# DLRM interaction tower on one core: two more fields found by matmul for tiles 2 and 3, two product banks, tile 1 moved by engines, the last tile in halves

## The chip, the cores and the metric

The kernel runs on one core of one Trainium2 chip. The metric is the device time of one execution in microseconds (us); the lower, the better. Engines are named as the profile names them: PE is TensorE (PEld its weight loads), DVE VectorE, ACT ScalarE, POOL GpSimd, SP SyncE, which only issues transfers (DMAs).

## The reference

For each of 512 samples, 26 sparse fields are looked up in 26 tables (1,000 to 125,000 rows of 128 fp32). With the dense vector they make 27 vectors of 128; all 351 products of two different vectors are taken, and a perceptron of three layers follows:

```
e = stack([tbl_0[ids[:, 0]], ..., tbl_25[ids[:, 25]]], axis=1)         # 512 x 26 x 128
combined = concatenate([dense[:, None, :], e], axis=1)                 # 512 x 27 x 128
z = einsum('bfd,bgd->bfg', combined, combined)[:, iu, ju]              # the 351 pairs f < g
h = concatenate([dense, z, dense], axis=1)                             # 512 x 607
h = maximum(h @ W_top1 + b_top1, 0)                                    # 512
h = maximum(h @ W_top2 + b_top2, 0)                                    # 256
y = h @ W_top3                                                         # 512 x 1
```

## The kernel before, in words

The order of the work is written out by hand, one list for each engine, with semaphores between them. The 512 samples are four tiles (t = 0 to 3) of 128.

**Fields by table.** Seven fields (`ONEHOT`) have small tables. SP loads each whole (`load_table`, L201), ACT and DVE split it into a high and a low part (`high` L548, `low` L666), a matmul spreads the field's ids over partitions (`spread_ids`), DVE and ACT compare them with row numbers, which gives a one-hot matrix (L658, L503, L508), and PE multiplies the parts by it (`look_up`, L346) for all 512 samples at once. ACT copies what is found into `CT` (`rows_found`), which holds for each sample its 27 vectors as columns.

**Fields by gather.** The other 19 fields are gathered by POOL with one indirect DMA for each tile and field (L270), 76 in all, in the order tile by tile and group by group (`GROUPS`, six groups a tile). PE transposes a group (`transposes`, L324) into `pT[0]` or `pT[1]` by turns, and DVE (even groups) or ACT (odd groups) copies it into `CT` (`evacuate_group`). A transposition waits for its gathers and for the copy of the group two before it.

**Products.** `products(t)` runs when all of a tile's `CT` is filled: two sets (`product_set`, L366) of 64 samples, each sample one matmul of its 32 columns by its 27 columns, which the profile shows as two. Each set fills one of four PSUM banks (`GRAM_BANKS`). ACT copies half the columns (`base_columns`), then DVE merges the rest under a mask (`merge`, L616); the result is in `MG`. It has to move to other partitions, into `Z`. For tiles 0 and 1 SP does it with 16 DMAs a tile (`BY_DMA = 2`, L243). For tiles 2 and 3 DVE and ACT each do half with small copies (`move`, `move_merged`), set by set, 8 copies for each set and engine (ACT L485, DVE L607 or L603).

**Layers.** `layer1` is 4 blocks of a dense part (`layer1_dense`, L371, `w1s` by `xT`) and 4 chunks of pairs (`layer1_pairs`, L381, which wait for `Z`); `hidden1` on DVE and ACT adds bias and ReLU, then `layer2` (L394), `hidden2`, `layer3` (L402) and `result` (L640). In the list of PE (L439 to L480) tile 0's and tile 1's layers lie between the transpositions of tile 2, `layer1(2)` between those of tile 3, and `layer2(2)` and `layer3(2)` behind `products(3)`. The tail is the dense part, the pairs, and layers 2 and 3 of tile 3, then one DMA out.

## Time and profile before

| what | us |
|---|---|
| device time, three runs | 127.47, 124.95, 127.33 (median 127.33) |
| the profiled execution's own time | 124.36 |
| its span in the profile | 122.6 |
| busy in the span: PE, PEld, DVE, ACT, POOL | 96.2, 78.1, 62.3, 57.5, 74.3 |
| mean granted TensorE clock, as a share of full speed | 0.916 |

The span runs from the first to the last instruction; 1.8 us of the own time lie outside it. All times in the rows below count from the span's start. A group's rows are runs of like instructions, merged: a start, a length, and how many. The granted clock is 1.00 at 2.4 GHz and 0.50 at 1.2 GHz.

### The profile page before, as it was taken

What the parts mean: (1) busy time and instruction counts of PE and PEld (TensorE: products, weight loads), DVE (VectorE), ACT (ScalarE), POOL (GpSimd) and SP (SyncE); (2) the same over time, 40 slices, a digit from 0 to 9 for tenths busy, and PEclk for the clock granted to TensorE, in tenths of its full rate; (3) what the DMA queues carried; (4) which work ended last, traced back from release to release, by engine and by line L of the source; (5) the groups of instructions that cost most, each with busy time, mean ns of one, the idle gap of its engine ahead of it and who ended that gap; (6) DMA issues with size and microseconds to landing.
All of it is one profiled execution on the core that took longest, in us unless ns stands there. A gap on an engine that the chain in (4) does not pass through costs nothing.

```text
span 122.6 us, 3516 instructions
## 1 busy us (share of the span) xinstructions
PE 96.2 (78%) x1480; PEld 78.1 (64%) x1480; DVE 62.3 (51%) x121; ACT 57.5 (47%) x104; POOL 74.3 (61%) x87
## 2 busy tenths in 40 slices
PE   4959999999999876439669877996343985699793
PEld 4637677686688565318659737875333984596790
DVE  5889999999999801610171050112168133155211
ACT  4497999799899221620110510232179024166121
POOL 4678787777877877878787777778787840000000
PEclk9999999999999999955579999999997699559999
DMA  3999999785494221323222331212121210000000
GB/s 56 232 237 223 215 201 178 197 224 140 121 319 96 64 71 48 79 65 85 70 70 67 78 78 46 64 43 68 44 70 43 70 43 0 5 5 0 0 0 1
DMA packets 8571, 11.39 MB, mean 93 GB/s; under 512 B 4096, under 2 KB 5888, under 8 KB 8544
## 3 DMA queue, kind: packets, MB, share of 16 engines
q1 hardware_dynamic: 6124, 6.19, 21.6%
q0 software_dynamic: 2432, 4.99, 15.6%
q8 instruction: 11, 0.18, 0.6%
q14 instruction: 4, 0.03, 0.1%
HBM read 10.70 MB, written 0.00 MB: 87 GB/s over the span
## 4 chain that ended last, share of the span: by engine, by line
PE 31%; POOL 30%; issue 16%; SPq 8%; ACT 6%; DMA 5%; DVE 3%; POOLq 0%
POOL rows L270 30%; PE pS L366 10%; PE pS L381 9%; SPq L243 8%; PE pS L394 6%; ACT Z L485 3%; PE pT L324 2%; DMA rows<-in_tbl_dram,ids_sb 2%; DMA ids_sb<-in_ids_dram 2%; ACT CT L485 2%; PE pT L381 1%; DMA Z<-MG 1%; PE pS L371 1%; DVE Z L603 1%; PE pS L402 1%
## 5 line engine op out<-in xcount | busy, mean ns | idle before, releaser
L270 POOL DMA_INDIRECT rows<-in_tbl_dram,ids_sb x76 | 73.0, 961 | 24.3 <-issue 22.2
L658 DVE TENSOR_TENSOR onehot<-row_f,pS 125x1536 fp32r<-125x1536 f32 x14 | 23.9, 1746 | 0.6 <-PE pS L333 0.6
L366 PE MATMUL pS<-CT 128*32 128x27 f32 x1024 | 15.4, 212 | 9.2 <-issue 5.2
L381 PE MATMUL pS<-Z,w1z 128*128 128x128 f32 x112 | 16.5, 294 | 7.1 <-ACT Z L485 3.7
L366 PEld LDWEIGHTS pS<-CT 128*32 128x32 f32 x1024 | 13.5, 128 | 12.0 <-issue 9.9
L381 PEld LDWEIGHTS pS<-Z,w1z 128*128 128x128 f32 x112 | 14.9, 207 | 7.9 <-DVE Z L607 3.8
L346 PE MATMUL pS<-onehot,high 125*128 125x512 f32 x56 | 16.0, 432 | 0.4 <-ACT high L485 0.4
L616 DVE COPY_PREDICATED MG<-mask,pS 128x208 f32<-128x208 int32 x8 | 3.0, 381 | 25.9 <-ACT MG L485 23.1
L324 PE MATMUL pT<-ident,rows 128*128 128x128 f32 x76 | 12.5, 291 | 3.9 <-DVE CT L603 2.5
L346 PE MATMUL pS<-onehot,low 125*128 125x512 f32 x56 | 14.0, 393 | 0.0
L485 ACT COPY CT<-pT 128x512 f32<-128x512 f32 (+1 forms) x12 | 11.1, 926 | 5.8 <-PE pT L324 5.8
L346 PEld LDWEIGHTS pS<-onehot,high 125*128 125x128 f32 x56 | 11.0, 208 | 3.3 <-ACT high L485 0.8
L324 PEld LDWEIGHTS pT<-ident,rows 128*128 128x128 f32 x76 | 8.5, 145 | 7.2 <-issue 4.2
L529 ACT ACTIVATE h<-pS,b_sb 128x128 f32<-128x128 f32 x7 | 2.2, 364 | 23.0 <-PE pS L381 18.8
L485 ACT COPY MG<-pS 128x224 f32<-128x224 f32 x8 | 2.8, 345 | 21.0 <-PE pS L366 21.0
L603 DVE COPY CT<-pT 128x384 f32<-128x384 f32 (+2 forms) x12 | 10.0, 833 | 4.7 <-PE pT L324 4.6
L346 PEld LDWEIGHTS pS<-onehot,low 125*128 125x128 f32 x56 | 10.4, 188 | 2.4 <-DVE low L666 0.2
L666 DVE TENSOR_TENSOR low<-tab,high 125x256 fp32r<-125x256 f32 x28 | 10.0, 417 | 0.4 <-ACT high L485 0.4
L394 PE MATMUL pS<-h,w_sb 128*128 128x128 f32 x64 | 9.4, 307 | 0.8 <-ACT h L529 0.8
L394 PEld LDWEIGHTS pS<-h,w_sb 128*128 128x128 f32 x64 | 8.7, 218 | 1.3 <-issue 0.8
L503 ACT ACTIVATE away<-pS,row_f 125x512 f32<-125x512 f32 x14 | 8.8, 682 | 1.5 <-PE pS L336 1.5
L485 ACT COPY CT<-pS 128x512 f32<-128x512 f32 x7 | 7.5, 1073 | 3.4 <-PE pS L346 2.8
(47 smaller groups left out, 83.6 us busy)
## 6 DMA issues: line engine op xcount, KB each, us to landing
tab<-in_tbl_dram SPq DMA_DIRECT2D x7, 480.0 KB
rows<-in_tbl_dram,ids_sb POOLq DMA_INDIRECT x76, 2.8
w1x<-in_W_top_dram SPq DMA_DIRECT2D x2, 256.0 KB, 6.2
w_sb<-in_W_top_dram SPq DMA_DIRECT2D x1, 512.0 KB, 10.6
Z<-MG SPq DMA_DIRECT2D x24, 16.0 KB
w1z<-in_W_top_dram SPq DMA_DIRECT2D x14, 26.0 KB
dense_sb<-in_r_dense_output_dram SPq DMA_DIRECT2D x1, 256.0 KB, 4.6
w1z<-in_W_top_dram SPq DMA_DIRECT2D x16, 4.0 KB
```

The lines of the kernel that those rows point to most:

```text
L243: sp.dma_start(Z[t % 2][PAD * j:PAD * (j + 1), s, 0:n, :], MG[t % 2][PAD * s:PAD * (s + 1), KZ * j:KZ * j + n, :]).then_inc(z_in[t], 16)
L270: pool.indirect_dma_start(out=rows[t % 2][:, PLACE[f], :], out_offset=None, in_=tables[f - 1][:, :], in_offset=bass.IndirectOffsetOnAxis(a ...
L324: last = nc.tensor.transpose(pT[i % 2][:, n, :], rows[t % 2][:, PLACE[f], :], ident[:, :])
L346: last = nc.tensor.matmul(pF[i % 2], part[:, i % 2, k * DIM:(k + 1) * DIM], onehot[:, i % 2, k, :], start=(part is high and k == 0), stop= ...
L366: last = nc.tensor.matmul(gram_bank(t, r)[PAD * s:PAD * (s + 1), :, q], sample, sample[:, 0:FIELDS], start=True, stop=True)
L381: last = nc.tensor.matmul(layer1_block(t, m), w1z[:, k, m * P:(m + 1) * P], Z[t % 2][:, :, k, :], start=False, stop=(k == KZ - 1))
L394: last = nc.tensor.matmul(pH[m][:, 2, :], w2_sb[:, k, m * P:(m + 1) * P], h1[t % 2][:, k, :], start=(k == 0), stop=(k == M1 - 1))
L485: return nc.scalar.copy(dst, src)
L503: last = nc.scalar.activation(away[:, a, :], pJ[i % 2][0:PT, :], ACT.Abs, bias=rows_of(i)[:, k:k + 1], scale=-1.0)
L603: return nc.vector.tensor_copy(dst, src)
L658: nc.vector.tensor_tensor(onehot[:, i % 2, ks, :], rows_of(i)[:, ks, None].to_broadcast(shape), pI[i % 2][0:PT, None, :].to_broadcast(shap ...
L666: last = nc.vector.tensor_tensor(low[:, i % 2, cols], tab[:, i % TABS, cols], high[:, i % 2, cols].bitcast(fp32), ALU.subtract)
```

## The change

1. **Fields 12 and 21.** For tiles 2 and 3 they are no longer gathered (72 indirect DMAs instead of 76); tiles 0 and 1 still gather them. Their tables of 1,250 rows are loaded by SP behind all pieces of `w1`, ahead of `w1x` and `w2`. Two more matmuls of 256 columns spread their ids ahead of the last early look-up. DVE makes the whole one-hot of each (`late_one_hot`, two instructions of 1,280 elements), ACT and DVE split the tables (10 chunks each), PE does 10 high and 10 low matmuls of 256 columns for each field (`look_up_late`), and ACT copies what is found (`late_rows_found`).
2. **Two product banks** instead of four. The look-ups of the late fields and layer 1 of the last tile use the banks set free.
3. **Tile 1 is moved by DVE and ACT**, and only tile 0 by DMA. For tiles 1 and 2 the move comes once for both sets, in 8 copies of 128 (or 64) elements on each engine instead of 16 of half the size.
4. **The order.** `layer2(0)` comes ahead of the first two groups of tile 2; `layer2(2)` and `layer3(2)` come ahead of `products(3)`, between the transpositions of tile 3.
5. **The last tile.** The dense part of layer 1 lies between the two product sets; each set is copied, merged and moved before ACT and DVE turn to the next; 9 matmuls that nobody reads (`FILL`, 18 in the profile's count) stand ahead of the pairs.
6. `w1s` takes the place of `w1x[:, 0, :]`, and its sum on DVE comes later.

The diff, cut:

```diff
+LATE = [12, 21]
-BY_DMA = 2
-GRAM_BANKS = 4
+GRAM_BANKS = 2
+BY_DMA = 1
+FILL = 9
-        last_blocks = [pS[:, 0, 0:P], pT[0][:, 0, :], pS[:, 1, 0:P], pT[1][:, 0, :]]
+        last_blocks = [pS[:, i, 0:P] for i in (2, 4, 3, 5)]
...
+        def layer2_block(t, m):
+            return pT[m][:, 2, :] if t == TILES - 1 else pH[m][:, 2, :]
...
-                    for f in GROUPS[i]:
+                    for f in GROUPS_OF[t][i]:
...
-        def move_merged(copy, quadrants, t, r, done):
-            q0 = r * PER_SET
+        def moves_done(t):
+            return t + 1 - BY_DMA if t < TILES - 1 else TILES - 1 - BY_DMA + SETS
+
+        def move_merged(copy, quadrants, t, samples, done):
...
+            def spread_late_ids(j):
+                pe.wait_ge(away_ready, NOH)
+                column = pick[:, LATE[j] - 1:LATE[j]].to_broadcast([TABLES, PT])
+                nc.tensor.matmul(late_ids(j)[0:PT, :], column, idr[:, EARLY * P:BATCH], start=True, stop=True
+                                 ).then_inc(spread_late, 1)
+
+            def look_up_late(j):
+                i = NOH + j
+                n = KT[i]
+                pe.wait_ge(high_ready, i + 1)
+                def found_by(part, ks):
+                    for k in ks:
+                        last = nc.tensor.matmul(late_found(j), part[:, i % 2, k * DIM:(k + 1) * DIM], late_onehot(i)[:, k, :],
+                                                start=(part is high and k == 0), stop=(part is low and k == n - 1))
+                    return last
+                pe.wait_ge(onehot_ready, 2 * i + 2)
+                found_by(high, range(n))
+                pe.wait_ge(low_ready, i + 1)
+                found_by(low, range(n)).then_inc(found_ps, 1)
...
+            def late_one_hot(j):
+                i = NOH + j
+                dve.wait_ge(spread_late, NL)
+                dve.wait_ge(found_ps, i - 1)
+                half = KT[i] // 2
+                for ks in (slice(0, half), slice(half, KT[i])):
+                    shape = [PT, ks.stop - ks.start, LATE_BATCH]
+                    nc.vector.tensor_tensor(late_onehot(i)[:, ks, :], rows_of(i)[:, ks, None].to_broadcast(shape),
+                                            late_ids(j)[0:PT, None, :].to_broadcast(shape),
+                                            ALU.is_equal).then_inc(onehot_ready, 1)
...
             t = TILES - 1
-            pe.wait_ge(merged, SETS * t)
-            for m in range(M1):
-                layer1_dense(t, m)
+            pe.wait_ge(y_ready, t)
+            products(t, between=lambda: [layer1_dense(t, m) for m in range(M1)])
+            for _ in range(FILL):
+                nc.tensor.matmul(pT[0][:, 0, :], ident[:, :], ident[:, :], start=True, stop=True)
             for m in range(M1):
                 layer1_pairs(t, m)
...
-            base_columns(3, 0)
-            base_columns(3, 1)
-            move(3, 0)
-            hidden2(2)
-            t = TILES - 1
-            move(t, 1)
+            for r in range(SETS):
+                base_columns(3, r)
+                move(3, r, r)
```

How the lists of the engines change at three places (a row is a run of like instructions; L427 is the products' line after the change, L361 the transpositions', L410 the late look-ups', L432 and L442 layer 1's, L455 layer 2's, L463 layer 3's, L549 the matmuls that nobody reads).

PE around tile 1, from the products of tile 0 to the first block of layer 1, before:

```order
L366 MATMUL pS<-CT 32x27 x128
L324 MATMUL pT<-ident,rows 128x128 x19
L366 MATMUL pS<-CT 32x27 x128
L324 MATMUL pT<-ident,rows 128x128 x3
L371 MATMUL pS<-xT,w1s 128x128
```

The same stretch of PE after:

```order
L427 MATMUL pS<-CT 32x27 x128
L361 MATMUL pT<-ident,rows 128x128 x7
L410 MATMUL pS<-onehot,high 128x256 x10
L410 MATMUL pS<-onehot,low 128x256 x10
L361 MATMUL pT<-ident,rows 128x128 x12
L427 MATMUL pS<-CT 32x27 x128
L410 MATMUL pS<-onehot,high 128x256 x10
L410 MATMUL pS<-onehot,low 128x256 x10
L432 MATMUL pS<-xT,w1x 128x128
```

Forty matmuls of the two late look-ups have come in, and the first group of tile 2 has gone behind layer 2 of tile 0.

DVE in the same stretch (L603, after L688, copies groups; L616, after L701, merges; L769 makes the late one-hots; L738 splits a table; L796 sums `w1s`; L692 moves tile 1), before:

```order
L616 COPY_PREDICATED MG<-mask,pS 128x13x16 x2
L603 COPY CT<-pT 128x3x4x32
L603 COPY CT<-pT 128x4x4x32
L603 COPY CT<-pT 128x2x4x32
L616 COPY_PREDICATED MG<-mask,pS 128x13x16 x2
```

The same stretch of DVE after:

```order
L769 TENSOR_TENSOR onehot<-row_f,pS 125x1280 x2
L738 TENSOR_TENSOR low<-tab,high 125x320 x4
L701 COPY_PREDICATED MG<-mask,pS 128x13x16 x2
L688 COPY CT<-pT 128x3x4x32
L769 TENSOR_TENSOR onehot<-row_f,pS 125x1280 x2
L688 COPY CT<-pT 128x4x4x32
L688 COPY CT<-pT 128x2x4x32
L738 TENSOR_TENSOR low<-tab,high 125x320 x4
L796 TENSOR_TENSOR w1x<-w1x 128x512
L730 MEMSET CT 128x128x5
L701 COPY_PREDICATED MG<-mask,pS 128x13x16 x2
```

The second late one-hot now stands between the copies of tile 1's first and third group.

PE from the last products to the end, before:

```order
L366 MATMUL pS<-CT 32x27 x128
L394 MATMUL pS<-h_0,w_sb 128x128 x8
L402 MATMUL pS<-h,w_sb 1x128 x2
L371 MATMUL pS<-xT,w1s 128x128
L371 MATMUL pT<-xT,w1s 128x128
...
L381 MATMUL pT<-Z,w1z 128x128 x4
L394 MATMUL pS<-h_1,w_sb 128x128 x8
L402 MATMUL pS<-h,w_sb 1x128 x2
```

The same stretch of PE after:

```order
L427 MATMUL pS<-CT 32x27 x64
L432 MATMUL pS<-xT,w1x 128x128 x4
L427 MATMUL pS<-CT 32x27 x64
L549 MATMUL pT<-ident 128x128 x9
L442 MATMUL pS<-Z,w1z 128x128 x16
L455 MATMUL pT<-h_1,w_sb 128x128 x8
L463 MATMUL pT<-h,w_sb 1x128 x2
```

Layers 2 and 3 of tile 2 have left the stretch, and the dense part stands between the sets.

## Rows read from the trace of the kernel before

**Rows 1.** The page: the chain that ended last, and the instruction queue.

```profile
PE 31%; POOL 30%; issue 16%; SPq 8%; ACT 6%; DMA 5%; DVE 3%; POOLq 0%
...
q8 instruction: 11, 0.18, 0.6%
```

**Rows 2.** Timeline of POOL, its last gather: start, length, engine, line, operation, count.

```profile
98.67 0.94 POOL L270 DMA_INDIRECT rows<-in_tbl_dram,ids_sb  x1 [0.30 <-issue]
```

**Rows 3.** The gathers' tile, last line of the view.

```profile
DMA to landing us min/median/max: 2.4/2.8/6.5
```

**Rows 4.** Timeline of PE up to tile 3; in brackets idle before, and releaser.

```profile
40.23 2.07 PE L346 MATMUL pS<-onehot,low 125*128 125x512 f32 x8
...
55.25 3.26 PE L366 MATMUL pS<-CT 128*32 128x27 f32 x162 [0.77 <-ACT CT L485]
...
63.49 1.16 PE L381 MATMUL pS<-Z,w1z 128*128 128x128 f32 x8 [1.02 <-DMA Z<-MG]
...
67.84 0.60 PE L324 MATMUL pT<-ident,rows 128*128 128x128 f32 x4
68.98 2.02 PE L394 MATMUL pS<-h,w_sb 128*128 128x128 f32 x16 [0.54 <-ACT h L529]
...
74.35 1.16 PE L381 MATMUL pS<-Z,w1z 128*128 128x128 f32 x8 [1.65 <-DMA Z<-MG]
...
82.39 0.66 PE L324 MATMUL pT<-ident,rows 128*128 128x128 f32 x4
...
87.79 1.39 PE L366 MATMUL pS<-CT 128*32 128x27 f32 x111 [1.84 <-issue]
...
93.97 2.05 PE L381 MATMUL pS<-Z,w1z 128*128 128x128 f32 x8 [3.66 <-ACT Z L485]
...
99.76 1.04 PE L324 MATMUL pT<-ident,rows 128*128 128x128 f32 x8
```

**Rows 5.** Timeline of SP's queue: the moves of `Z` of tiles 0 and 1.

```profile
49.25 23.92 SPq L243 DMA_DIRECT2D Z<-MG  x32
```

**Rows 6.** Groups of instructions by line and form: busy, mean ns | idle before, releasers.

```profile
L270 POOL DMA_INDIRECT rows<-in_tbl_dram,ids_sb x76 | 73.0, 961 | 24.3 <-issue 22.2 <-DMA ids_sb<-in_ids_dram 1.4 <-PE pT L324 0.6
L658 DVE TENSOR_TENSOR onehot<-row_f,pS 125x1536 fp32r<-125x1536 f32 x14 | 23.9, 1746 | 0.6 <-PE pS L333 0.6
...
L485 ACT COPY CT<-pT 128x512 f32<-128x512 f32 x8 | 8.6, 1075 | 1.9 <-PE pT L324 1.9
...
L485 ACT COPY Z<-MG 27x64 f32<-27x64 f32 x24 | 5.8, 241 | 0.3
...
L616 DVE COPY_PREDICATED MG<-mask,pS 128x208 f32<-128x208 int32 x8 | 3.0, 381 | 25.9 <-ACT MG L485 23.1 <-issue 2.8
...
L485 ACT COPY Z<-MG 27x32 f32<-27x32 f32 x8 | 1.7, 213 | 0.1
```

**Rows 7.** Windows: length, then PE, PEld, DVE, ACT, POOL busy; granted clock; DMA.

```profile
55.30:61.20 5.90, 4.96 (x257) 4.47 (x257) 0.38 (x1) 0.34 (x1) 4.40 (x5) 0.50 0.31 78
...
83.90:89.10 5.20, 3.16 (x256) 2.73 (x256) 0.38 (x1) 0.34 (x1) 3.98 (x5) 1.00 0.21 58
94.00:97.00 3.00, 3.00 (x14) 3.00 (x15) 0.63 (x1) 0.91 (x1) 2.39 (x3) 0.50 0.24 70
```

**Rows 8.** Timeline of PE from tile 3's last transpositions.

```profile
101.63 0.85 PE L324 MATMUL pT<-ident,rows 128*128 128x128 f32 x4 [0.83 <-DVE CT L603]
103.35 2.71 PE L366 MATMUL pS<-CT 128*32 128x27 f32 x208 [0.88 <-ACT CT L485]
107.36 0.86 PE L366 MATMUL pS<-CT 128*32 128x27 f32 x48 [1.29 <-issue]
108.15 3.27 PE L394 MATMUL pS<-h,w_sb 128*128 128x128 f32 x16
...
114.09 1.16 PE L381 MATMUL pS<-Z,w1z 128*128 128x128 f32 x8 [0.75 <-DVE Z L603]
```

**Rows 9.** Timeline of ACT: the base columns of tile 3's second set.

```profile
108.29 0.34 ACT L485 COPY MG<-pS 128x224 f32<-128x224 f32 x1 [2.90 <-PE pS L366]
```

More of the change, by code:

```diff
@@ L35 @@
 GATHERED = [f for group in GROUPS for f in group]
+GROUPS_OF = [[[f for f in group if t < EARLY or f not in LATE] for group in GROUPS] for t in range(TILES)]
 PLACE = {f: n for n, f in enumerate(GATHERED)}
@@ L143, in dlrm_tower @@
         idt_in = sem("idt_in")
-        tab_in = [sem(f"tab_in{i}") for i in range(NOH)]
+        tab_in = [sem(f"tab_in{i}") for i in range(NOH + NL)]
         dense_in = sem("dense_in")
@@ L226, in _ @@
             each = -(-len(pieces) // (NOH - TABS))
-            for i in range(TABS, NOH):
+            for i in range(TABS, NOH + NL):
                 load_table(i)
@@ L317, in transposes @@
             def transposes(t, i):
-                pe.wait_ge(gathered[t % 2][i], 16 * len(GROUPS[i]) * (t // 2 + 1))
+                pe.wait_ge(gathered[t % 2][i], 16 * sum(len(GROUPS_OF[u][i]) for u in range(t % 2, t + 1, 2)))
                 if i >= 2:
@@ L420, in _ @@
                     transposes(0, g)
+                if i == NOH - 1:
+                    for j in range(NL):
+                        spread_late_ids(j)
                 look_up(i)
@@ L423, in _, with products @@
                     spread_ids(i + 2)
-            def products(t):
+            def products(t, between=None):
                 pe.wait_ge(ct_pad, t + 1)
@@ L430, in products @@
                     product_set(t, r)
+                    if between and r == 0:
+                        between()
             def layer1(t):
@@ L540, in _, with high_part @@
             act.wait_ge(row_f_ready, len(kinds))
-            for i in range(NOH):
-                if i == 0:
-                    one_hot(i)
+            def high_part(i):
                 act.wait_ge(tab_in[i], 32)
@@ L548, in _, with late_rows_found @@
                 copy(high[:, i % 2, 0:n], tab[:, i % TABS, 0:n]).then_inc(high_ready, 1)
+            def late_rows_found(j):
+                act.wait_ge(found_ps, NOH + j + 1)
+                copy(all_columns(LATE[j], EARLY), by_quadrant(late_found(j))).then_inc(late_ready, 1)
+            for i in range(NOH):
+                if i == 0:
+                    one_hot(i)
+                high_part(i)
                 if i == 0:
@@ L616, in merge, with move @@
                 nc.vector.copy_predicated(merged_columns(t, r, SHIFT), keep, gram_bank(t, r)[:, 0:SHIFT, :]).then_inc(merged, 1)
-            def move(t, r):
-                dve.wait_ge(merged, SETS * t + r + 1)
-                dve.wait_ge(h1_ps, 2 * (t - 1))
-                move_merged(copy if t == TILES - 1 else copy_one_port, BY_ENGINE[1], t, r, z_dve)
+            def move(t, first, last):
+                dve.wait_ge(merged, SETS * t + last + 1)
+                if t >= 2:
+                    dve.wait_ge(h1_ps, 2 * (t - 1))
+                move_merged(copy if t == TILES - 1 else copy_one_port, BY_ENGINE[1], t,
+                            slice(first * PER_SET, (last + 1) * PER_SET), z_dve)
             def hidden1(t):
@@ L639, in result, with low_part @@
                 dve.wait_ge(y_ps, t + 1)
-                nc.vector.tensor_copy(y[:, t * P:(t + 1) * P], pY).then_inc(y_ready, 1)
+                nc.vector.tensor_copy(y[:, t * P:(t + 1) * P], layer3_row(t)).then_inc(y_ready, 1)
             def pad(t):
                 nc.vector.memset(CT[:, t * P:(t + 1) * P, FIELDS:PAD], 0.0).then_inc(ct_pad, 1)
+            def low_part(i):
+                dve.wait_ge(tab_in[i], 32)
+                dve.wait_ge(high_ready, i + 1)
+                n = KT[i] * DIM // LOW_PARTS
+                for part in range(LOW_PARTS):
+                    cols = slice(part * n, (part + 1) * n)
+                    last = nc.vector.tensor_tensor(low[:, i % 2, cols], tab[:, i % TABS, cols],
+                                                   high[:, i % 2, cols].bitcast(fp32), ALU.subtract)
+                last.then_inc(low_ready, 1)
             dve.wait_ge(row_i_ready, len(kinds))
@@ L660, in _ @@
                                             ALU.is_equal).then_inc(onehot_ready, 1)
-                dve.wait_ge(tab_in[i], 32)
-                dve.wait_ge(high_ready, i + 1)
-                n = KT[i] * DIM // LOW_PARTS
-                for part in range(LOW_PARTS):
-                    cols = slice(part * n, (part + 1) * n)
-                    last = nc.vector.tensor_tensor(low[:, i % 2, cols], tab[:, i % TABS, cols],
-                                                   high[:, i % 2, cols].bitcast(fp32), ALU.subtract)
-                last.then_inc(low_ready, 1)
+                low_part(i)
                 for g in FIRST_GROUPS.get(i, ()):
```

169 lines of the change are left out of this document (102 added, 67 removed).

## The prediction

> **What bounds the kernel now.** I read the chain that ended last first, then the timeline of PE, then the windows with the granted clock, and POOL's timeline. The chain gives PE 31% and POOL 30% of the span [rows 1]. POOL's share is its row of gathers up to tile 1: 76 gathers took 73.0 us and 22.2 us of issue between them, 1.25 us each [rows 6]. The reader should then see that POOL does not set the end. Its last gather starts at 98.67 [rows 2] and lands by the median of 2.8 us [rows 3] at about 101.5. Its group is the second half of the four transpositions that start at 101.63, at about 102.05, and these had waited for a copy on DVE [rows 8]. From tile 1 on the bound is PE's own list and the waits between PE, ACT and DVE: for Z by DMA at 63.49 and at 74.35, for Z by engines at 93.97 (3.66 us), for the copies ahead of each product stage (0.77 and 0.88), and the tail behind the last products [rows 4, 8].
>
> Two things make PE slower than its list. In its product stages it stands still with nothing to wait for, 1.84 us in tile 2 and 1.29 in tile 3 [rows 4, 8]. And its clock is granted at 0.50 for all of tile 1's products and for 94 to 97, where it had idled 3.66 us before, against 1.00 in tile 2's products [rows 4, 7]. Layer 1 took 4.35 us in tile 0 (63.49 to 67.84) and 5.79 in tile 2 (93.97 to 99.76), so that low stretch cost 1.4 [rows 4]. The products of a tile took 5.2 us at the high level and 5.9 at the low one [rows 7].
>
> **The change part by part.** All of it is laid along PE's list, in the span's times.
>
> *Up to tile 1's products.* Two spreads of 256 columns come ahead of the last early look-up, at most 0.26 us each, since 8 matmuls of 512 columns take 2.07 [rows 4]: +0.4 for the products of tile 0, no less than 0.26 if columns alone count. Each late look-up is 20 matmuls of 256 columns, a form the trace does not have. Its ends are half the pace of 512 columns, 2.6 us, and the whole pace, 5.2; I take 2.6, as half the columns stream. The first fills a place where PE idled for copies and gathers. What is late there is DVE: its second late one-hot, 2 x 1.746 x 1280/1536 = 2.9 us [rows 6], stands ahead of the copy of the third group, which the fifth group's transposition waits for. Tile 0's merges, done by 49.25 before, as SP's moves show [rows 5], are done by about 49.6. DVE then copies the first group (0.9) to 50.5, makes the one-hot to 53.4 and copies the third (1.0) to 54.4; a copy of four fields takes 1.1 on ACT [rows 6], and I put DVE's a little below. The last transposition starts near 54.7 and the products 1.3 behind it, as in tile 3 (102.05 to 103.35): 56.0 against 55.25, +0.75. The two late tables (1.3 MB) stand ahead of w1x and w2 on SP's queue; these are needed only from 57 on, and I cost that at nothing. If the second late table itself landed after 47, ACT, whose second high part stands ahead of the base columns, would hold up all of tile 1, by up to 3 us.
>
> *Tile 1's products to tile 2's.* The products take 5.2 to 5.9 us, I take 5.5: done at 61.5. The second late look-up makes it 64.1. Z of tile 0 by DMA came at 63.49 and comes 0.4 later with its merge, so this look-up is nearly covered by that wait, and layer 1 of tile 0 starts at 64.2: +0.7. Without the cover the look-up would cost its whole 2.6. Layer 1 of tile 1 had waited for its DMA until 74.35. Now DVE and ACT move tile 1 right behind its merge, 2.3 us (below), by 64.5, so this wait of 1.65 goes. What is late next is PE's own list, with 7 transpositions (0.9) ahead of layer 3 of tile 0: 74.15, or -0.2. Of the four transpositions at 82.39 one is gone and one lies in layer 3's wait; the products of tile 2, from 84.0 [rows 7], start at 83.6: -0.4. Two banks instead of four cost nothing: the merge that a set waits for is that of the tile before.
>
> *Tile 2.* Its move was 16 copies on each engine, 0.24 us each on ACT, 3.9 in all. Now it is 8, of which six have 128 elements. From 32 to 64 elements a copy grows by 28 ns [rows 6]; two more such steps make 0.30 us, with 0.24 below and the double, 0.48, above: 6 x 0.30 + 2 x 0.24 = 2.3 (1.9 to 3.4). It begins 0.15 later against the products, since it waits for both merges. Layer 1 starts at 92.45: -1.5. The wait is then some 2.3 us instead of 3.66, and I take the clock to stay at 1.00, so that layer 1 takes 4.35, done at 96.8: -2.95. Here layers 2 and 3 of tile 2 come in: hidden 1 takes 1.1 (67.84 to 68.98), layer 2 another 2.0 [rows 4], four transpositions 0.6, ACT's copy of them 1.1, the last group, its copy and the start 1.5. The products of tile 3 start at 103.15, only 0.2 earlier than before: the gain up to here goes into layers 2 and 3 of tile 2, and is paid back behind the products. The four gathers that go bring POOL's end 4 x 1.25 = 5.0 us forward; in this trace PE would need none of it.
>
> *The tail.* From the start of the products to the pairs it was 10.74 us (103.35 to 114.09) [rows 8]: products 4.8, layers 2 and 3 of tile 2, of which 3.27 for layer 2 at the low clock, and moves. After, it is 64 samples, the dense part, 64 samples. Layer 1 is 40 matmuls in 4.35 us, 0.11 each; the dense part has 8: 0.9. PE's standstill ended 4.0 us behind the start, and 48 matmuls of 0.86 us followed. Now the dense part lies ahead of it and some 116 matmuls follow, so the second set is done between 4.8 (all at the high level) and 6.4 us (all at the low one) behind the start. I take 5.3. Then ACT's base columns start 0.14 later and take 0.34 [rows 9], the merge 0.4, eight copies of 0.24 2.0, hand-overs 0.2: the pairs start 8.35 behind the products: -2.4. The first set's move of 2.0 us lies beside the dense part and the second set; if the second set came sooner, ACT would be the bound, at 7.9. The 18 matmuls that nobody reads, 2.0 us, end inside the last move. From the pairs to the end nothing changes: 122.6 - 114.1 = 8.5.
>
> The standstill is weighed against a rule. The instruction queue moved 0.18 MB in 11 packets [rows 1], 16 KB each, and the two standstills lie where the instructions are shortest; I read them as instructions that come too late. The Trainium skill's page "Runtime: NRT & Kernel Launch", section "Instruction fetch mechanics", says that blocks of 16 KiB, 256 instructions, are fetched and that the cost of crossing a boundary is mostly hidden. The size agrees with the row, the hiding does not (1.84 and 1.29 us). By the page's rule the last products would be done some 0.5 us sooner and the sum be that much lower.
>
> **The sum.** -0.2 up to the last products and -2.4 behind them make -2.6: span 120.0, own time 124.36 - 2.6 = 121.8. The median of the runs shown is 2.97 above the profiled execution. Taken along whole, it makes 124.7. What is in it no view shows. If it lies in late gathers or in more stretches at the low clock, the change is less open to both: POOL ends 5 us sooner, and PE idles less. So I take a gain of 3.3 on the median: 124.0.
>
> **The rivals.**
> (a) *The low clock stays.* The wait ahead of layer 1 of tile 2 still lets it fall (1.4 us), tile 1's products run low (0.4), and the late look-up behind them too (0.5). Gain 0.3; median 127.0. For it: 2.3 us of idle are left of the 3.66 after which it fell; against it: after 1.65 of idle, at 74.35, eight matmuls took the same 1.16 as at 63.49 [rows 4].
> (b) *The gathers do set the end.* Then all of their 5.0 us show, and 2.4 of the tail: own time 117.0, median 119.9. For it: POOL's 30% of the chain; against it: the last landing at 101.5, and PE later.
> (c) *Slower: the tail falls to the low clock.* The place is the last pairs and layer 2, the price 3.7 for the pairs (their 3.7 us doubled) and 1.2 for layer 2 (3.27 against 2.02): +4.9 - 2.6, own time 126.7, median 129.6. It decides from the point where the clock is at 0.50 when the pairs start and stays there. For it: layer 2 behind these very products took 3.27; against it: the matmuls put in ahead of the pairs.
> (d) *The halves don't overlap.* The second set comes late behind a longer standstill, at 7 us, and the pairs start 10 us behind the products. Gain 0.9; median 126.4.
>
> **How the numbers follow.** The forecast has 0.50, (a) 0.22, (b) 0.08, (c) 0.08, (d) 0.12. Two per cent of the median are 2.55 us, about what a measurement of this kernel can tell from no change. The forecast's own spread is 0.8 from the look-up's pace, the level in tile 1's products and the second set, and 1.5 from how the runs stand to the profile; four fifths of it lie over 2%. With (b), and a little of (a) and (d), faster is 0.55; slower is (c), 0.08; the same is 0.37. The range of 120.8 to 127.7 leaves out most of (b) and (c).
>
> **What would show it.** Right: tile 1's products near 56; layer 1 of tile 0 near 64, with the late look-up ending there; PE's wait for Z of tile 2 near 2.3 us, and the clock at 1.00 behind it; the last products near 103; the pairs 8.4 us later; POOL's last gather near 93.7, and nobody waiting for it. Wrong: last products well before 102 (then ACT's copies or the gathers weigh otherwise), or eight matmuls of the last pairs over 1.2 us.

## The result, and the profile after

The kernel after took 128.91 us (median of 4 runs, 128.37 to 129.92), the kernel before 126.14 on the same chip (4 runs, 123.56 to 127.47). The ratio is 1.038, with a 95% interval of 1.023 to 1.054: slower. Ratios, here and below, are taken from those runs of each kernel that lie within 1.5% of its fastest, so that a ratio can differ from that of the medians. The forecast was 124.0 with a range up to 127.7, so both its sign and its range missed. The profiled execution of after took 129.29 us over a span of 127.5, 4.9 us more than the profiled one of before; by the ratio it would be 4.8. So the two traces can be laid side by side, and the difference is to be found in them.

Every time below is from a span's start. The stages are named by what PE starts: P0 to P3 are the products of tiles 0 to 3, L(0) and L(2) the pairs of layer 1 of tiles 0 and 2, "pairs" those of tile 3. All are read from the timelines of PE. Of the kernel before they are the rows in [rows 4] and [rows 8].

| | P0 | P1 | L(0) | P2 | L(2) | P3 | pairs | span |
|---|---|---|---|---|---|---|---|---|
| before | 43.4 | 55.3 | 63.5 | 84.0 | 94.0 | 103.4 | 114.1 | 122.6 |
| forecast | 43.8 | 56.0 | 64.2 | 83.6 | 92.5 | 103.2 | 111.5 | 120.0 |
| after | 47.6 | 61.1 | 70.8 | 89.4 | 98.1 | 111.2 | 119.1 | 127.5 |

Against the forecast, the way to P0 took 3.8 us more, P0 to P1 1.3 more, P1 to L(0) 1.5 more, L(0) to P2 0.7 less, L(2) to P3 2.4 more and the tail 0.4 less. These and two remainders (-0.2 from P2 to L(2), -0.1 behind the pairs) make the 7.5 us, but for rounding.

**The front.** The timeline of PE of after, from the last early look-up to the first block of layer 1 (it answers to the first rows of [rows 4]):

```profile
41.33 2.03 PE L383 MATMUL pS<-onehot,low 125*128 125x512 f32 x8
47.60 3.15 PE L427 MATMUL pS<-CT 128*32 128x27 f32 x182 [4.24 <-ACT CT L558]
51.37 1.28 PE L427 MATMUL pS<-CT 128*32 128x27 f32 x74 [0.61 <-issue]
...
53.99 2.46 PE L410 MATMUL pS<-onehot,high 125*128 125x256 f32 x10
56.27 1.37 PE L410 MATMUL pS<-onehot,low 125*128 125x256 f32 x10
...
61.08 1.21 PE L427 MATMUL pS<-CT 128*32 128x27 f32 x103 [0.89 <-ACT CT L558]
...
65.23 1.44 PE L427 MATMUL pS<-CT 128*32 128x27 f32 x117 [1.57 <-issue]
66.60 2.50 PE L410 MATMUL pS<-onehot,high 125*128 125x256 f32 x10
68.90 1.81 PE L410 MATMUL pS<-onehot,low 125*128 125x256 f32 x10
...
70.77 1.06 PE L442 MATMUL pS<-Z,w1z 128*128 128x128 f32 x8
```

PE's look-ups ended about 43.3, and the products then waited 4.24 us for a copy of ACT. The timeline of ACT says what that copy stood behind:

```profile
45.35 1.26 ACT L558 CAST high<-tab 125x1280 fp32r<-125x1280 f32 x1 [4.81 <-DMA tab<-in_tbl_dram]
46.52 1.04 ACT L558 COPY CT<-pS 128x512 f32<-128x512 f32 x1
47.69 1.26 ACT L558 CAST high<-tab 125x1280 fp32r<-125x1280 f32 x1
```

The chain of waits gives the transfer itself, and SP's timeline what was issued around it:

```profile
32.79 12.54 DMA tab<-in_tbl_dram
```

```profile
32.41 1.76 SPq L240 DMA_DIRECT2D tab<-in_tbl_dram  x4
...
35.56 3.45 SPq L268 DMA_DIRECT2D b_sb<-in_b_top_dram  x1
39.06 6.35 SPq L269 DMA_DIRECT2D b_sb<-in_b_top_dram  x1
```

The first late table's high part does not concern tile 0. But it stands in ACT's list ahead of the copy of the rows that the last early look-up found, and the last piece of its table took 12.54 us to land. The windows of after show the DMA engines busy all that time (before, the same two windows had a share of 0.59 and 0.20):

```profile
36.00:40.00 4.00, 4.00 (x21) 3.06 (x20) 4.00 (x6) 3.97 (x6) 3.09 (x4) 1.00 0.99 207
40.00:44.00 4.00, 3.36 (x15) 2.37 (x13) 3.90 (x9) 0.54 (x2) 3.08 (x4) 1.00 1.03 281
```

Behind its wait of 4.24 us PE ran tile 0's products with a granted clock of 0.50 (in before, where the wait was 1.10, it was 1.00), and so the first half of the late look-up, 2.46 us for the 1.37 of the second. The window of tile 0's products:

```profile
47.60:52.60 5.00, 4.38 (x257) 4.09 (x257) 1.20 (x4) 1.61 (x2) 3.78 (x5) 0.50 0.25 66
```

**Tile 2.** PE's timeline, which answers to the last rows of [rows 4], the move on ACT, and the clock in the windows of tile 1's products, of layer 1 and of the tail:

```profile
98.12 2.05 PE L442 MATMUL pS<-Z,w1z 128*128 128x128 f32 x8 [2.18 <-ACT Z L558]
...
105.28 0.49 PE L361 MATMUL pT<-ident,rows 128*128 128x128 f32 x3
```

```profile
95.64 2.33 ACT L558 COPY Z<-MG 27x128 f32<-27x128 f32 x8 [0.45 <-DVE MG L701]
```

```profile
61.10:66.70 5.60, 3.42 (x257) 2.96 (x257) 2.38 (x6) 0.35 (x1) 4.38 (x5) 0.99 0.31 75
...
98.10:105.20 7.10, 7.08 (x38) 7.10 (x39) 1.26 (x3) 0.97 (x1) 0.00 (x0) 0.58 0.01 2
111.10:119.10 8.00, 6.11 (x282) 5.64 (x283) 3.67 (x18) 4.44 (x18) 0.00 (x0) 1.00 0.01 4
```

The move and the wait came as forecast. The clock behind the wait did not: a mean of 0.58 over layer 1, which took 7.16 us for 4.35.

**The tail.** PE from the last products (answers to [rows 8]) and POOL's last gather ([rows 2]):

```profile
111.18 1.28 PE L427 MATMUL pS<-CT 128*32 128x27 f32 x128 [0.91 <-ACT CT L558]
112.39 1.16 PE L432 MATMUL pS<-xT,w1x 128*128 128x128 f32 x8
...
114.66 1.21 PE L427 MATMUL pS<-CT 128*32 128x27 f32 x118 [0.87 <-issue]
115.79 1.38 PE L549 MATMUL pT<-ident 128*128 128x128 f32 x10
118.11 1.16 PE L549 MATMUL pT<-ident 128*128 128x128 f32 x8 [0.94 <-issue]
119.11 3.74 PE L442 MATMUL pS<-Z,w1z 128*128 128x128 f32 x32
```

```profile
93.64 0.94 POOL L304 DMA_INDIRECT rows<-in_tbl_dram,ids_sb  x1 [0.30 <-issue]
```

The pairs follow the products by 7.93 us, for 10.74 before. The tail gained what was forecast. No row of PE waits for a gather from P2 on.

### The profile page after: what moved, and what is told of

Its sections match the earlier page's. It is cut to its first block, busy times and chain, and to the rows that moved or that the text cites. A ratio compares the mean times of both kernels' runs of the same rounds, so it can differ in the third digit from the quotient of the medians.

```text
span 127.5 us, 3641 instructions
## 1 busy us (share of the span) xinstructions
PE 103.6 (81%) x1536; PEld 86.6 (68%) x1536; DVE 71.7 (56%) x134; ACT 62.2 (49%) x108; POOL 70.6 (55%) x84
## 4 chain that ended last, share of the span: by engine, by line
PE 57%; DMA 14%; issue 11%; ACT 6%; SPq 6%; DVE 4%; ACTq 0%
PE pS L442 13%; PE pS L427 11%; DMA tab<-in_tbl_dram 10%; PE pS L383 7%; PE pS L410 6%; PE pT L361 5%; PE pS L455 5%; DMA dense_sb<-in_r_dense_output_dram 4%; SPq L251 3%; PE pS L432 3%; ACT CT L558 3%; PE pT L549 2%; ACT Z L558 2%; PE pT L455 1%; SPq L240 1%
## 5 line engine op out<-in xcount | busy, mean ns | idle before, releaser
L304 POOL DMA_INDIRECT rows<-in_tbl_dram,ids_sb x72 | 69.2, 961 | 23.0 <-issue 21.6
L427 PE MATMUL pS<-CT 128*32 128x27 f32 x1024 | 14.3, 205 | 12.3 <-ACT CT L558 6.9
L427 PEld LDWEIGHTS pS<-CT 128*32 128x32 f32 x1024 | 12.5, 120 | 14.8 <-issue 9.6
L442 PE MATMUL pS<-Z,w1z 128*128 128x128 f32 x128 | 19.0, 303 | 2.2 <-ACT Z L558 2.2
L442 PEld LDWEIGHTS pS<-Z,w1z 128*128 128x128 f32 x128 | 17.9, 218 | 2.3 <-DVE Z L692 2.3
L738 DVE TENSOR_TENSOR low<-tab,high 125x256 fp32r<-125x256 f32 (+1 forms) x36 | 13.4, 434 | 1.9 <-ACT high L558 1.9
L701 DVE COPY_PREDICATED MG<-mask,pS 128x208 f32<-128x208 int32 x8 | 3.1, 383 | 19.1 <-ACT MG L558 19.1
L688 DVE COPY CT<-pT 128x384 f32<-128x384 f32 (+3 forms) x12 | 9.2, 766 | 7.4 <-PE pT L361 7.4
L361 PE MATMUL pT<-ident,rows 128*128 128x128 f32 x72 | 12.1, 294 | 1.3 <-DVE CT L688 0.8
L558 ACT CAST high<-tab 125x1024 fp32r<-125x1024 f32 (+1 forms) x9 | 9.9, 1102 | 5.8 <-DMA tab<-in_tbl_dram 5.7
L383 PEld LDWEIGHTS pS<-onehot,low 125*128 125x128 f32 x56 | 10.5, 187 | 2.6
L361 PEld LDWEIGHTS pT<-ident,rows 128*128 128x128 f32 x72 | 8.6, 149 | 4.0 <-issue 3.8
L558 ACT COPY CT<-pS 128x512 f32<-128x512 f32 (+1 forms) x9 | 8.7, 967 | 3.9 <-PE pS L410 2.8
L558 ACT COPY Z<-MG 27x64 f32<-27x64 f32 (+2 forms) x32 | 8.2, 258 | 2.2 <-DVE MG L701 1.9
```

The source lines that it names most:

```text
L304: pool.indirect_dma_start(out=rows[t % 2][:, PLACE[f], :], out_offset=None, in_=tables[f - 1][:, :], in_offset=bass.IndirectOffsetOnAxis(a ...
L361: last = nc.tensor.transpose(pT[i % 2][:, n, :], rows[t % 2][:, PLACE[f], :], ident[:, :])
L383: last = nc.tensor.matmul(pF[i % 2], part[:, i % 2, k * DIM:(k + 1) * DIM], onehot[:, i % 2, k, :], start=(part is high and k == 0), stop= ...
L427: last = nc.tensor.matmul(gram_bank(t, r)[PAD * s:PAD * (s + 1), :, q], sample, sample[:, 0:FIELDS], start=True, stop=True)
L442: last = nc.tensor.matmul(layer1_block(t, m), w1z[:, k, m * P:(m + 1) * P], Z[t % 2][:, :, k, :], start=False, stop=(k == KZ - 1))
L558: return nc.scalar.copy(dst, src)
```

## The experiments

Where no ratio is given, the median stands with its range. The kernel before was measured again beside each group of experiments, with medians of 126.81 (e1 to e4), 126.87 (e5 to e8), 126.91 (e9 to e12) and 126.55 (e13 and e14).

The milestones of a kernel come from one execution. How far that can be trusted, P0 shows: it was 47.2 to 49.6 in the three kernels that wait there for the late table (after, e4, e9), and 43.3 to 46.3 in the others. e4, e6 and e10 were profiled in the longest of their runs.

| | P0 | P1 | L(0) | P2 | L(2) | P3 | pairs | span |
|---|---|---|---|---|---|---|---|---|
| e1 | 44.6 | 58.3 | 68.3 | 87.0 | 96.0 | 108.5 | 116.6 | 125.0 |
| e2 | 45.5 | 57.6 | 68.6 | 87.3 | 96.8 | 109.5 | 117.8 | 126.1 |
| e3 | 43.6 | 56.9 | 62.9 | 81.5 | 90.2 | 104.3 | 112.2 | 120.7 |
| e4 | 49.6 | 63.1 | 73.0 | 91.7 | 100.0 | 110.1 | 120.9 | 129.4 |
| e5 | 44.4 | 58.0 | 64.5 | 84.1 | 95.2 | 108.0 | 115.7 | 124.1 |
| e6 | 43.5 | 56.7 | 63.2 | 81.8 | 90.4 | 104.5 | 113.2 | 123.3 |
| e7 | 43.9 | 55.2 | 63.9 | 84.4 | 93.3 | 105.1 | 112.5 | 121.0 |
| e8 | 44.2 | 58.8 | 65.8 | 84.4 | 92.2 | 104.0 | 112.4 | 120.7 |
| e9 | 47.2 | 61.8 | 71.9 | 90.6 | 99.0 | 112.0 | 120.2 | 128.6 |
| e10 | 46.3 | 59.1 | 66.8 | 86.9 | 95.7 | 105.8 | 116.9 | 125.6 |
| e11 | 44.5 | 55.0 | 63.8 | 84.9 | 93.4 | 103.6 | 112.6 | 121.0 |
| e12 | 44.8 | 57.5 | 66.3 | 87.1 | 96.3 | 106.5 | 116.8 | 125.3 |
| e13 | 43.3 | 56.4 | 62.7 | 83.0 | 92.1 | 104.0 | 111.6 | 120.0 |
| e14 | 44.7 | 58.1 | 67.8 | 86.4 | 95.2 | 108.2 | 116.2 | 124.5 |

### e1: the copy ahead of the late table's high part

```diff
+            rows_found(NOH - 1)
             high_part(NOH)
-            rows_found(NOH - 1)
```

> Only ACT's order changes: the copy of the last early look-up's rows into CT now comes ahead of the first late table's high part, which in the changed kernel waited for its table until 45.35. Theory 1 (the table's landing holds tile 0's products through ACT's queue): products of tile 0 start at 43.9 instead of 47.6, the first late look-up stays covered, and the span falls by 3 to 3.8 us, to about 124. Rival (the late tables hold the program in any case, through the first late look-up and the DVE's low part): the products of tile 0 start early, but tile 1's start no more than 1 us earlier than 61.1, and the span falls by less than 1.5 us.

ACT's timeline: the copy no longer waits for a table, and the wait for it has shrunk.

```profile
43.47 1.02 ACT L558 COPY CT<-pS 128x512 f32<-128x512 f32 x1 [2.87 <-PE pS L383]
45.11 1.26 ACT L558 CAST high<-tab 125x1280 fp32r<-125x1280 f32 x1 [0.62 <-DMA tab<-in_tbl_dram]
```

P0 came 3.05 us sooner, the span was 2.5 shorter. The runs had 126.99 us (123.56 to 129.22) against 126.81. One place in ACT's list cost 3 us of P0. Undoing it alone shows no gain over the kernel before: the medians are level, and the runs spread too far for more.

### e2: the first late table earlier on SP's queue

```diff
-            for i in range(TABS, NOH + NL):
+            for i in range(TABS, NOH):
                 load_table(i)
+                if i == NOH - 1:
+                    load_table(NOH)
                 load_pairs(pieces[(i - TABS) * each:(i - TABS + 1) * each])
+            load_table(NOH + 1)
```

> Only SP's order changes: the first late table is issued right behind the last early one, ahead of the last third of the pieces of w1, and waits for its slot there (free at about 25.5). Theory 1: the table lands by 36 to 39, ACT does not wait, products of tile 0 start at 43.9 and the span is about 124. Rival (the transfers are short of bandwidth, so the order does not matter much): it lands after 42 or another transfer (the last early table, w1x) becomes the late one, and the span falls by less than 1.5 us.

ACT's timeline: the first high part ran at 42.19 without a wait, but the second table was late instead:

```profile
48.09 1.26 ACT L561 CAST high<-tab 125x1280 fp32r<-125x1280 f32 x1 [2.69 <-DMA tab<-in_tbl_dram]
```

P0 is at 45.5, the runs at 127.37 (124.38 to 128.04). So the lateness went over to the other table. The order on ACT is the cheaper cure.

### e3: all of the change but the late fields

`LATE = []`, without the late one-hots, splits, look-ups and their waits: tiles 2 and 3 gather fields 12 and 21 again. Two banks, tile 1 by engines and the half-by-half tail stay.

> Fields 12 and 21 are gathered for all tiles again, with no late tables, one-hots or look-ups; all the rest of the change stays (two banks, tile 1 moved by engines, the new order, the last tile in halves). Theory 1: everything that made the changed kernel slower lies in the late fields, so this runs at 120 to 122.5 of span, faster than before. Rival 2 (the new order of layers and the low clock ahead of tile 2's layer 1 cost as much as the tail gives): the span is 123 or more, level with before.

It took 122.56 us (122.47 to 122.73), a ratio of 0.9756 (0.970 to 0.981): faster than before by 1.9 to 3.0%, and faster than after. The milestones lie within 2.3 us of the forecast's and the span within 0.7, and nearly all of the 6.8 us between it and after lies in P0 (4.0) and between P1 and L(0) (3.7), against 1.0 that it loses between L(2) and P3. PE's timeline shows that Z of tile 0 is there when the products end, without a wait:

```profile
61.04 1.56 PE L427 MATMUL pS<-CT 128*32 128x27 f32 x95 [1.32 <-issue]
...
62.85 1.06 PE L442 MATMUL pS<-Z,w1z 128*128 128x128 f32 x8
...
100.56 0.44 PE L361 MATMUL pT<-ident,rows 128*128 128x128 f32 x2 [0.49 <-DMA rows<-in_tbl_dram,ids_sb]
102.92 0.44 PE L361 MATMUL pT<-ident,rows 128*128 128x128 f32 x2 [1.92 <-DMA rows<-in_tbl_dram,ids_sb]
```

### e4: matmuls that nobody reads in the wait ahead of layer 1 of tile 2

```diff
+            for _ in range(WAIT_FILL):
+                nc.tensor.matmul(pS[:, 3, 0:P], ident[:, :], ident[:, :], start=True, stop=True)
```

> Ten matmuls that nobody reads (20 in the profile's count, 2.2 us at the high clock) fill PE's wait for tile 2's Z; nothing else changes. In the changed kernel layer 1 of tile 2 then took 7.2 us from 98.1 instead of 4.35, at the low clock. If the idle time there lets the clock fall, layer 1 takes 4.4 to 5 us and the span falls by 2 to 2.8 us, to about 125. If the clock falls for the products ahead of it, which are short matmuls with a standstill, it takes over 6 us still and the span is within 0.7 us of 127.5.

PE's timeline of e4, from layer 1 of tile 2 to the last products:

```profile
99.95 1.13 PE L443 MATMUL pS<-Z,w1z 128*128 128x128 f32 x8
...
104.27 0.49 PE L362 MATMUL pT<-ident,rows 128*128 128x128 f32 x3
...
113.77 0.30 PE L428 MATMUL pS<-CT 128*32 128x27 f32 x2 [2.38 <-issue]
114.00 2.08 PE L433 MATMUL pS<-xT,w1x 128*128 128x128 f32 x8
```

Layer 1 took 4.3 us with the clock at 1.00, as expected. But a standstill of 2.38 us came in the last products and then the dense part at the low level. From L(2) to the end it took 29.4 us, as after did. The runs had 128.52 us, ratio 1.021 (1.013 to 1.030), where after has 1.038 (1.023 to 1.054). The intervals overlap, and the profiled execution, 131.16 us, was the longest of five. So a gain of one or two us is neither shown nor excluded.

### e5 and e6: one late field; no unread matmuls

e5 is e1 with `LATE = [21]`; e6 is e3 with `FILL = 0`.

> Field 21 alone is looked up late for tiles 2 and 3, field 12 is gathered again; ACT copies the last early field's rows ahead of the late table's high part. So one late table, one-hot and look-up instead of two, the look-up lying between tile 1's transpositions where PE idles. Theory 1 (the second look-up, uncovered at 3.4 us, and the late table in ACT's queue made the change slower, while the gathers do bound the last tile once the rest is faster): layer 1 of tile 0 starts near 63, as in e3_gathered (62.9), the last products start near 102.3 instead of 104.3, since two gathers (2.5 us) are gone, and the span is 118 to 119.5. Rival (any late table costs the front of the program more than its gathers give): layer 1 of tile 0 starts at 65 or later and the span is 120.7 or more.

> e3_gathered without the 9 matmuls that nobody reads ahead of the last pairs. If they hold TensorE's clock up over the wait for Z, the pairs or layer 2 of tile 3 now run at the low clock for a part, and the span is 1 to 3 us longer than 120.7. If the clock does not fall in those 3 us anyway, the span is within 0.3 us of it.

e5 took 126.47 us, ratio 0.998 (0.990 to 1.005). L(0) is at 64.5, so the uncovered look-up is gone. But PE's timeline shows that tile 2's products then stood still twice, and L(2) came at 95.2:

```profile
87.80 2.04 PE L427 MATMUL pS<-CT 128*32 128x27 f32 x128 [2.20 <-issue]
91.53 0.32 PE L427 MATMUL pS<-CT 128*32 128x27 f32 x6 [1.69 <-issue]
```

In e6 the pairs took 5.44 us, for 3.81 in e3 (PE's timeline of e6):

```profile
113.20 5.44 PE L442 MATMUL pS<-Z,w1z 128*128 128x128 f32 x32 [2.95 <-ACT Z L553]
```

The runs had 123.50 us, ratio 0.975 (0.959 to 0.991). So in these two traces the pairs took 1.6 us less behind the unread matmuls. That these kept the clock up is likely and not shown: e6's second set, ahead of the wait, had run at 0.50 already (1.93 us for 1.29 in e3), e6 was profiled in its longest run, and the ratio is no other than e3's.

### e7: tile 1 by DMA again

e3 with `BY_DMA = 2`, without `move(1, 0, 1)` on either engine.

> e3_gathered with tile 1 moved by SP's DMAs again. Layer 1 of tile 1 waits for them: its pairs start at 74 or later instead of 72.2. Theory 1 (with all fields gathered, the last tile's start is set by the gathers, 3 us behind what PE would need): the last products start at 104.3 still, and the span is within 0.7 us of 120.7. Rival (PE's chain sets it): the span is 1.5 to 2.5 us longer.

The runs had 122.50 us, ratio 0.9754 (0.967 to 0.984), the same as e3. Layer 1 of tile 1 started at 75.0 for 72.2, but hardly because of its DMA, for which the weight load of its first pairs waited 0.31 us. PE came to it late: its products of tile 1 began 1.7 us earlier than in e3, and then it stood waiting for Z of tile 0, which e3 never did, and layer 1 of tile 0 took 5.9 us for 4.4, its first matmuls at the low level (PE's timeline):

```profile
63.86 2.08 PE L442 MATMUL pS<-Z,w1z 128*128 128x128 f32 x8 [2.12 <-DMA Z<-MG]
```

P3 came only 0.75 later, since e3 waits for gathers in tile 3. Moving tile 1 by engines is worth nothing that can be measured here.

### e8: both late look-ups ahead of tile 1's products

e1, with the second look-up, its one-hot and its copy moved between the transpositions of tile 1:

```diff
+            transposes(1, 2)
+            transposes(1, 3)
             look_up_late(1)
+            transposes(1, 4)
+            transposes(1, 5)
+            products(1)
```

> e1_act_order with both late look-ups on PE between tile 1's transpositions, ahead of its products, and both late one-hots on DVE ahead of tile 0's merges. Theory 1 (the second look-up behind tile 1's products was not covered by the wait for Z of tile 0): layer 1 of tile 0 starts 2.5 to 3.5 us earlier than the 68.3 of e1_act_order, and the span is 2.5 to 3.5 us shorter. Rival (DVE is what both look-ups wait for): tile 1's products start 2.5 us or more later than the 58.3 of e1_act_order, and the span is within 1 us of it.

PE's timeline of e8, with the second look-up:

```profile
54.83 1.40 PE L410 MATMUL pS<-onehot,high 125*128 125x256 f32 x10
56.06 1.30 PE L410 MATMUL pS<-onehot,low 125*128 125x256 f32 x10
```

P1 came 0.5 us later than in e1 and L(0) 2.5 sooner; the span was 120.7 for 125.0. The runs had 123.88 (122.53 to 126.19), and the profiled one was the shortest. The second look-up took 2.5 us here for 3.6 in e1, and most of it filled a wait. The rest of the 4.3 us between the spans lies behind L(0), in shorter standstills in tile 2's products and a shorter low stretch in its layer 1. The two shortest runs, 122.53 and 122.82, are at e3's time: with both look-ups covered the late fields cost next to nothing, and bring nothing.

### e9 to e12: the loads behind the tables, filling again, the tail whole

e9 is after with SP waiting for both late tables before `w1x` and `w2`; e10 is e8 with 9 unread matmuls ahead of layer 1 of tile 2; e11 is e3 with the last tile's products whole, both merges and then both moves; e12 is e10 with e9's waits.

> The changed kernel with one thing added: SP issues w1x, w2 and the biases only when both late tables have landed. In the changed kernel the first late table was issued at 32.8 and landed at 45.35 with the DMA engines fully busy from 36 to 44. Theory 1 (w1x and w2, 1 MB issued right behind, take a share of the engines from the tables): the table lands by 41 to 42, tile 0's products start at 44 to 44.5 instead of 47.6. Rival (transfers are served in the order of issue, and the backlog ahead of the table makes it late): it lands at 45 still.

> e8_both_early with 9 matmuls that nobody reads (18 in the profile's count) in PE's wait for Z of tile 2. If the low clock there is all that is lost, layer 1 of tile 2 takes 4.4 us instead of 5.9 and the span is 1.2 to 1.6 us shorter than that of e8_both_early (120.7): 119.3. Rival (as e4_wait_fill hinted: the clock falls later instead, in the last products): the last products' first set or the dense part runs at the low clock, and the span is within 0.6 us of 120.7.

> e3_gathered with the last tile whole again: both product sets, then the dense part; both copies, both merges, then both moves. If the halves are what shortened the tail, the pairs start 1.5 to 2.5 us later behind the products than the 7.9 of e3_gathered, and the span is 122.2 to 123.2. If it was the placing of layers 2 and 3 of tile 2 ahead of the products, the span is within 0.5 us of 120.7.

> All that helped together: e8_both_early, the late tables ahead of w1x and w2 as in e9_tables_first, and the matmuls of e10_early_fill. If the late tables still held the front (in e8_both_early the second one landed at 47.5 with ACT waiting), tile 1's products start 1 us or more earlier than 58.8, and the span is 117.5 to 119. Rival (DVE, with two one-hots and two table splits, sets tile 1's products): they start at 58.5 or later, and the span is that of e10_early_fill.

e9 has a single run, 130.38 us. With nothing issued behind the two tables the first, issued at 33.2, was still late, as ACT shows. Its last piece took 11.27 us to land, for 12.54 in after and 14.28 in e4, whose front is after's: most of the time is the backlog ahead of it and the two tables' own transfer, not the loads behind them.

```profile
44.91 1.26 ACT L560 CAST high<-tab 125x1280 fp32r<-125x1280 f32 x1 [3.38 <-DMA tab<-in_tbl_dram]
```

e10: 124.70 us, ratio 0.990 (0.973 to 1.006), not better than e8. Layer 1 took 4.3 us again. In the profiled execution, the longest of four, a standstill of 2.10 us in the last products and a low level in the filling behind them took more than that back (PE's timeline):

```profile
109.21 1.16 PE L433 MATMUL pS<-xT,w1x 128*128 128x128 f32 x8 [2.10 <-issue]
...
112.92 4.21 PE L554 MATMUL pT<-ident 128*128 128x128 f32 x18
```

e11: 123.63 us, ratio 0.989 (0.971 to 1.006). From P3 to the pairs it took 9.03 us, for 7.9 in e3. So of the tail's gain of 2.8 us, some 1.1 is the halves; the other 1.7 is that layers 2 and 3 of tile 2 have left it, and these are paid ahead of P3. The split is of two single executions, of which e11 stood still 1.96 us in its last products and e3 did not. e12: 127.59 us, ratio 1.018 (1.003 to 1.033). Its P1 was at 57.5 and the products took 8.2 us with standstills of 1.58 and 1.68. It did not combine the gains, and says little of the loads. But it bears on the filling: layer 1 of tile 2 took 4.3 us as in e4 and e10, and from there to the end the clock stayed at 1.00.

### e13 and e14: what the gathers are worth, and what the loads cost

e13 is e3 without the four gathers of fields 12 and 21 of tiles 2 and 3, and with nothing in their place. e14 is e1 without the loads of the two late tables; the late look-ups run on what the buffers hold. In both, these two fields of tiles 2 and 3 are not the reference's.

> e3_gathered, but POOL leaves out the four gathers of fields 12 and 21 for tiles 2 and 3, and nothing takes their place (the transpositions read the rows of tiles 0 and 1, so these two fields of the last two tiles are not the reference's). It prices the best that any late look-up could bring. Theory 1 (in e3_gathered PE waits 2.4 us for gathers of tile 3, 0.5 and 1.9): the last products start 2 to 2.4 us earlier than 104.3 and the span is 118.3 to 119. Rival (what PE waits for next, ACT's copies and layers 2 and 3, is right behind): less than 1 us.

> The changed kernel without the loads of the two late tables; the late look-ups multiply what lies in their slots from earlier tables (and zeros), so fields 12 and 21 of tiles 2 and 3 are not the reference's; all instructions of ACT, DVE and PE stay, with one small DVE memset more. Theory 1 (the loads cost the front 3.8 us through ACT's wait, the look-ups the rest): tile 0's products start at 44.2 to 45.3 (ACT's first high part still stands ahead of the last rows), layer 1 of tile 0 at 67.5 to 68.5, and the span is 123.5 to 125. Rival (the loads also slow what runs beside them, gathers and the fetch of instructions, up to tile 1's products): layer 1 of tile 0 starts at 66.5 or earlier, and the span is under 123.

e13: 121.56 us (120.54 to 122.34) against e3's 122.56. No gather is waited for in tile 3, but ACT's copy stands right behind, and P3 comes 0.4 us sooner (PE's timeline, with the start of layer 1 of tile 0):

```profile
62.65 2.07 PE L448 MATMUL pS<-Z,w1z 128*128 128x128 f32 x8
...
64.94 1.60 PE L448 MATMUL pS<-Z,w1z 128*128 128x128 f32 x8
...
102.66 0.41 PE L367 MATMUL pT<-ident,rows 128*128 128x128 f32 x2 [0.31 <-ACT CT L559]
103.95 1.28 PE L433 MATMUL pS<-CT 128*32 128x27 f32 x128 [0.88 <-ACT CT L559]
```

The 0.4 is not the whole worth of the gathers. In this execution layer 1 of tile 0 fell to the low level and P2 came 1.5 us later than in e3; from P2 to P3 it took 20.9 us, for 22.8. So without the four gathers that stretch is 1.9 us shorter, and the medians of the two kernels, measured at different times, differ by 1.0. So late fields can bring some 1 to 2 us here, if they cost nothing at all. e14: 125.91 us (124.77 to 126.39), P0 at 44.65 and L(0) at 67.8, within 0.5 us of e1. So the 1.3 MB of loads cost next to nothing in themselves, and the 3 us of after's P0 are the place in ACT's list.

## Why the prediction was wrong

**The late tables, "I cost that at nothing".** This is the step that failed first. It looked at who reads `w1x` and at the second table, and had the right kind of stall in view ("ACT ... would hold up all of tile 1, by up to 3 us"), but one high part too late. The first one stands ahead of `rows_found(6)`, on which P0 waits. It cost 3.05 us of P0 (after against e1), and e1 itself was 0.75 later than forecast (44.55 for 43.8). e14 rules out the rival that the loads slow everything.

**The first late look-up, "fills a place where PE idled".** In part. What was late was not DVE: its one-hot ended at 57.1, and it then waited for PE, as its timeline shows:

```profile
54.23 2.86 DVE L769 TENSOR_TENSOR onehot<-row_f,pS 125x1280 fp32r<-125x1280 f32 x2
58.12 1.09 DVE L688 COPY CT<-pT 128x512 f32<-128x512 f32 x1 [1.03 <-PE pT L361]
```

PE had spent 3.5 us on the look-up for a forecast of 2.6, with its first half at the low level. From P0 to P1 it took 1.3 us more than forecast.

**The second, "nearly covered".** Wrong. The products took 5.5 us as forecast, but Z of tile 0 was no longer late behind them. The prediction had Z come 20.1 us behind P0 and the products done 17.7 behind it, which left 2.4 us to fill. In after the products were done 19.0 us behind P0, since P1 had slipped by the first look-up. In e3 and e13 it had slipped as much by waits for gathers, and Z is not waited for at all. In e7 and e11, with P1 only 11.3 and 10.5 us behind P0, PE did wait for it, 2.12 and 2.59 us. In after, e3 and e13 P1 was 13.2 to 13.5 behind P0, and the cover was gone; the forecast had 12.2. The prediction named the price without cover, "its whole 2.6", and the pace was 0.13 us a matmul at the high level (1.30 for 10), as taken; here the first half ran at the low level (2.50 for 10), so it was 4.0 us.

**"I take the clock to stay at 1.00."** Wrong: 7.16 us for 4.35, +2.8 us. Rival (a) had this at 1.4. Of its other two places, tile 1's products ran at 0.99, and only the look-up behind them low. Whether mending the level there pays stays open: e4, e10 and e12 restored it, none of them was clearly faster for it, and e4's times do not exclude a gain of one or two us.

**Two banks, the move, the wait.** Right: the move took 2.33 us for 2.3, the wait 2.18 for 2.3, and no products wait for a merge. The last gather was at 93.64 for 93.7, and nobody waited. From L(0) to P2 PE's list took 18.65 us in after and e3 alike, for a forecast of 19.4.

**The tail.** Right in size: 7.93 us for 8.35. The second set was done 4.7 us behind the start, for 5.3. The prediction did not divide the gain; by e11 the halves are 1.1 us of it. The unread matmuls did not quite end inside the last move: ACT's move ended at 118.66, and they at 119.1, through a standstill of 0.94 among them.

**The instruction fetch.** The prediction read PE's standstills with no releaser as instructions that come too late, and counted on one in the last products. The traces bear out both. After has 0.61, 1.57, 1.42, 0.87 and 0.94 us of them in P0 to P3 and the matmuls behind. The Trainium skill's page "Runtime: NRT & Kernel Launch", section "Instruction fetch mechanics", calls the cost of crossing a block's boundary mostly hidden; here it is again not hidden. What the traces add is the time. The instruction queue moved one packet, started at 91.97, ahead of tile 2's standstill of 92.94 to 94.36 (after's DMA view from 91 to 92 us: packets, MB, share):

```profile
q8 instruction: 1, 0.02, 6.2%
```

In all sixteen traces, every one of the 70 standstills of this kind over 0.5 us ends 2.2 to 3.0 us after such a packet starts.

**The median against the profile.** The prediction gave the change 0.7 us for being "less open" to late gathers and low stretches. Nothing bears that out for after. e3, though, had the narrowest runs of all (0.3 us), and before the widest (123.6 to 130.4); why is open.

**The rivals.** (c) has the right sign for another reason: the tail was at 1.00. (b) had 5.0 us for the gathers and falls with e13: 1 to 2 us, then the next wait stands in their place. (d) did not happen. No rival held the mechanism that decided.

Still open: why the products of tile 1 took 6.8 us in e8 (in e12, at 8.2, they hold two of the standstills behind a packet); and what the backlog ahead of the late table is made of.

## What to carry to other kernels

When work is added to an engine's in-order list, ask of each added wait what stands behind it in that list, from the first such wait on; here a cast for later tiles stood ahead of the copy that everything waited for, and swapping two lines brought tile 0's products forward by 3 us. Before paying for a replacement, take the thing to be replaced out with nothing in its place and see what the time does: the four gathers were worth 1 to 2 us, and the two look-ups took PE 3.5 and 4.0 us. Even where waits covered them (e8) they brought no gain. A wait that is to cover new work must be measured again after all the other edits, for they may have closed it.
